# Routing of an expert layer reordered: shared expert in 11 chunks, multiplied on VectorE, list of tokens ahead of the packed words

## The chip, the cores and the metric

The kernel runs on one core of one Trainium2 chip. The metric is the device time of one execution in microseconds (us). Engines: PE is TensorE (PEld its weight loads), DVE VectorE, ACT ScalarE, POOL GpSimd, SP SyncE, which here only issues transfers.

## The reference

Four layers work on x of 4 x 256 tokens with 256 features, each on a layernorm of x, with its result added to x: latent attention, experts, rotary attention, experts. The two expert layers compute the same function, cut to what matters here:

```python
gu = x @ se_gate_up_w.T                                  # shared expert, 704 + 704 columns
shared = silu(gu[:, :704]) * gu[:, 704:] @ se_down_w.T
shared = shared * sigmoid(x @ shared_gate_w.T)
probs = softmax(x @ gate_w.T)                            # 60 experts
weights, sel = top_k(probs, 4)
# each token's 4 experts, of 176 inner columns:
# acc + cw_e * ((silu(g) * u) @ w2_e.T), with g, u = x @ w13_e.T
return shared + sparse
```

## The kernel before

All is float32. `experts` (L893) has two phases; each is a block with one program per engine, and a block ends when all five engines are done with it. The order in each program is written out by hand, with semaphores between the engines; there is no planner.

**Routing** (L975 to L1271). DVE normalizes the 8 tiles of 128 tokens (`Norm.vector`, L149; the power for 1/sqrt is POOL's, L168), PE turns them (L176), ACT copies them out (L183), SP stores the normalized rows in DRAM (L1047). PE multiplies the logits (L1095). DVE does the softmax, takes the best four (L1184, L1187), writes a one-hot of 32 x 60 columns per token row (L1190) and sums it per tile to `chosen` (L1193). PE counts with triangular matrices (L1106 to L1112). From the counts DVE derives each expert's place, fills lists of 32-token slots (L1198 to L1224), PE turns the lists to one row (L1120), and DVE makes from it `load_of` (L1239), the list of experts to load (`row_ready` lets SP issue 16 experts, 32 transfers, L953 and L954), and then `words` (L1241 to L1247), one packed integer per step that says which entries of the weight ring a step uses. Then the lists of tokens: per tile DVE writes `in_step`, `in_row` and `with_value` (L1257 to L1261), and PE adds them up in bank 3 (L1130). `ids` (L1269) lets POOL gather the first six steps' rows (L963).

Between these, PE does the first half of the shared expert, in 12 units: 6 chunks of 128 columns (704 padded to 768) x 2 halves of 512 tokens; a unit is a gate and an up product in two banks, 4 matmul instructions (L1084), which the profile shows as two entries each. 3 units come before `chosen_ready`, 4 before the lists, 3 in them (at tiles 2, 4, 6) and 2 behind them. ACT evacuates a unit with Silu and Copy (L1150, L1151), POOL multiplies the two (L1061).

**Expert steps** (L1274 to L1634). 47 steps of four slots of 32 tokens each, in 24 pairs: POOL gathers the rows of a step, PE turns them (L1395), multiplies by the experts' weights (`gate_up`, L1413 and L1418), ACT and DVE form h, PE turns it (`turn_h`, L1431) and multiplies again (`down`, L1444 and L1449); DVE and ACT copy weights for lanes 1 to 3 (L1571, L1580, L1496, L1504), ACT scales y (L1528), POOL scatters it to DRAM (L1360). A load of an expert beyond the first 16 waits for a free ring entry. The second half of the shared expert, `shared_down(t)` for 8 tiles (6 instructions each, L1381): tiles 0 and 1 ahead of the first step, tiles 2 and 3 before the last `turn_h`, tile 4 behind it, then the last `down`, then tiles 5 to 7. At the end SP loads y back (L1344), and DVE folds the four values of a token (L1619, L1622) and adds both parts to x (L1595, L1630).

## Time and profile before

| | |
|---|---|
| median of 3 runs | 908.27 us (903.81 to 911.01) |
| profiled execution, its own time | 910.1 us |
| its span, first to last instruction | 908.2 us |
| mean granted TensorE clock | 0.947 |
| busy: PE, DVE, ACT, POOL | 85%, 63%, 47%, 40% |
| first expert layer, routing | about 245 to 326 us |
| its expert steps | about 326 to 501 us |
| rotary attention | about 501 to 653 us |
| second expert layer | about 653 to 908 us |

The page's strips, 40 slices of 22.7 us each, a digit is a tenth:

```profile
PE   4989999999698969999994588878698969999993
DVE  2455565556459537777746577777569347787835
POOL 1023232222302256777730233433412347777720
PEclk9999999999969989999998699999879989999997
DMA  8500000000012928999204000000013919999106
```

In the strips the expert steps are the stretches with DMA at 9; the routing stage lies before each, with POOL at 2 or 3 and PE, DVE, and later DMA, high in turn. A matmul's end is modelled, so a busy PE is not always PE at its peak. The granted clock is in parts of 2.4 GHz; it has two levels, 1.2 and 2.4.

### The profile page before, as it was taken

What the parts mean: (1) busy time and instruction counts of PE and PEld (TensorE: products, weight loads), DVE (VectorE), ACT (ScalarE), POOL (GpSimd) and SP (SyncE); (2) the same over time, 40 slices, a digit from 0 to 9 for tenths busy, and PEclk for the clock granted to TensorE, in tenths of its full rate; (3) what the DMA queues carried; (4) which work ended last, traced back from release to release, by engine and by line L of the source; (5) the groups of instructions that cost most, each with busy time, mean ns of one, the idle gap of its engine ahead of it and who ended that gap; (6) DMA issues with size and microseconds to landing.
All of it is one profiled execution on the core that took longest, in us unless ns stands there. A gap on an engine that the chain in (4) does not pass through costs nothing. (4 is left out here: it accounts for less than half of the span.)

```text
span 908.2 us, 20997 instructions
## 1 busy us (share of the span) xinstructions
PE 771.9 (85%) x6128; PEld 468.1 (52%) x6128; DVE 570.6 (63%) x1772; ACT 430.3 (47%) x1094; POOL 364.7 (40%) x373
## 2 busy tenths in 40 slices
PE   4989999999698969999994588878698969999993
PEld 4556566665463644444463355655454544544462
DVE  2455565556459537777746577777569347787835
ACT  2355444454232127777750446556331137777740
POOL 1023232222302256777730233433412347777720
PEclk9999999999969989999998699999879989999997
DMA  8500000000012928999204000000013919999106
GB/s 310 218 1 1 1 1 1 1 1 1 1 47 66 344 78 279 385 389 393 92 8 185 1 1 2 2 1 1 1 47 115 340 36 321 392 388 384 57 2 231
DMA packets 52942, 116.39 MB, mean 128 GB/s; under 512 B 9740, under 2 KB 14794, under 8 KB 52320
## 3 DMA queue, kind: packets, MB, share of 16 engines
q1 hardware_dynamic: 43808, 98.24, 29.5%
q0 software_dynamic: 9024, 16.82, 5.4%
q8 instruction: 53, 0.87, 0.4%
q14 instruction: 57, 0.47, 0.2%
HBM read 107.40 MB, written 15.47 MB: 135 GB/s over the span
## 5 line engine op out<-in xcount | busy, mean ns | idle before, releaser
L707 POOL TENSOR_TENSOR prob<-prob,rinv 128x512 f32<-128x512 f32 (+1 forms) x128 | 105.6, 826 | 239.5 <-DVE rinv L839 239.5
L1360 POOL DMA_INDIRECT y_rows<-y,dest x94 | 103.3, 1099 | 74.0 <-ACT y L1528 51.2
L1413 PE MATMUL banks<-w,xgT 128*32 x376 | 128.6, 464 | 3.4 <-DVE lane L1571 2.4
L647 ACT ACTIVATE prob<-prob,nmax 128x128 f32<-128x128 f32 (+1 forms) x256 | 113.5, 446 | 36.9 <-DVE nmax L832 36.7
L1418 PE MATMUL banks<-lane,xgT 128*32 128x352 f32 x1128 | 130.1, 465 | 0.0
L963 POOL DMA_INDIRECT xg<-xn_rows,ids x94 | 106.9, 1137 | 40.7 <-issue 25.1
L1571 DVE COPY lane<-w 128x704 f32 x188 | 94.3, 542 | 20.3 <-issue 16.7
L1496 ACT ACTIVATE lane<-w 128x704 f32 x94 | 74.3, 791 | 49.0 <-issue 28.8
L1449 PE MATMUL banks<-lane,hTs 128*32 128x256 f32 x1128 | 97.4, 379 | 0.0
L848 DVE COPY probT<-T 128x512 f32<-128x512 f32 (+1 forms) x128 | 70.3, 550 | 43.2 <-PE T L487 42.5
L1444 PE MATMUL banks<-w,hTs 128*32 x376 | 96.2, 379 | 0.0
L1084 PE MATMUL banks<-xnT,w_se_up 128*128 128x512 f32 x192 | 93.1, 639 | 0.0
L832 DVE CUSTOM_DVE_ANT_0 prob<-S,mask 128x128 f32<-128x128 f32 (+1 forms) x256 | 80.1, 352 | 14.2 <-PE S L453 12.8
L487 PE MATMUL T<-ident,prob 128*128 128x128 f32 x384 | 63.7, 281 | 10.6 <-ACT qT L625 5.6
L1580 DVE COPY lane<-w 128x512 f32 x188 | 72.2, 425 | 0.0
L1061 POOL TENSOR_TENSOR shT<-sg,up 128x512 f32<-128x512 f32 x24 | 30.3, 1268 | 103.7 <-ACT up L1151 103.7
L487 PEld LDWEIGHTS T<-ident,prob 128*128 128x128 f32 x384 | 44.5, 142 | 40.4 <-issue 22.3
L1444 PEld LDWEIGHTS banks<-w,hTs 128*32 128x32 f32 x376 | 41.2, 110 | 45.9 <-issue 29.7
L1413 PEld LDWEIGHTS banks<-w,xgT 128*32 128x32 f32 x376 | 33.6, 109 | 59.7 <-issue 59.4
L1084 PEld LDWEIGHTS banks<-xnT,w_se_up 128*128 128x128 f32 x192 | 38.4, 206 | 44.5 <-issue 44.0
L1504 ACT ACTIVATE lane<-w 128x512 f32 x94 | 58.1, 618 | 0.0
L453 PE MATMUL S<-kT,qT 128*128 128x128 f32 (+1 forms) x256 | 52.7, 330 | 3.8 <-ACT qT L632 3.8
(188 smaller groups left out, 1378.9 us busy)
## 6 DMA issues: line engine op xcount, KB each, us to landing
w<-w_dram SPq DMA_DIRECT2D x120, 352.0 KB
w<-w_dram SPq DMA_DIRECT2D x120, 256.0 KB
w<-y_rows SPq DMA_DIRECT2D x16, 512.0 KB, 7.1
w_wq_nopeT<-wq_nopeT_dram SPq DMA_DIRECT2D x1, 2048.0 KB, 8.4
w_wo_a<-wo_a_dram SPq DMA_DIRECT2D x1, 2048.0 KB, 15.2
xn_rows<-xn SPq DMA_DIRECT2D x2, 1024.0 KB, 4.4
w_se_up<-se_up_dram SPq DMA_DIRECT2D x1, 1536.0 KB, 19.4
xg<-xn_rows,ids POOLq DMA_INDIRECT x94
```

The costliest lines, as they stand in the source:

```text
L487: last = pe.transpose(T[use.bank][:, at:at + P], prob[:, p % 4, j, kb * P:(kb + 1) * P], g["ident"][:, :])
L647: last = act.activation(prob[:, p % 4, j, 0:w], prob[:, p % 4, j, 0:w], ACT.Exp, bias=nmax[:, i, h:h + 1], scale=-1.0, accum_out=rsum[:, i ...
L707: pool.tensor_tensor(prob[:, p % 4, :, 0:w], prob[:, p % 4, :, 0:w], rinv[:, i, 2 * p:2 * p + 2].unsqueeze(2).broadcast_to([P, 2, w]), ALU ...
L832: last = dve.tensor_tensor_reduce(prob[:, p % 4, j, 0:w], S[p % 4][:, j * 256:j * 256 + w], g["mask"][:, 2 * P - w:2 * P], -1.0, 3e38, ALU ...
L963: pool.indirect_dma_start(xg[:, k % STEP_DEPTH, :], None, g["xn_dram"], bass.IndirectOffsetOnAxis(ap=ids[:, k:k + 1].bitcast(U32), axis=0) ...
L1084: last = pe.matmul(bank[up_bank(n) + s][:, :], g["se_up"][:, c, col:col + P], g["xnT"][:, c, half * 512:(half + 1) * 512], start=(c == 0), ...
L1360: pool.indirect_dma_start(g["y_dram"], bass.IndirectOffsetOnAxis(ap=dest[:, k:k + 1].bitcast(U32), axis=0), y[:, k % YD, :], None, bounds_ ...
L1413: pe.matmul(G[p % 2][0:SLOT, s, 0:2 * INTER], xgT[:, p % 2, s, c, 0:SLOT], w13[:, bass.ds(at[k], 1), c, :].rearrange("p a n -> p (a n)"), ...
L1418: last = pe.matmul(G[p % 2][rows, s, 0:2 * INTER], xgT[:, p % 2, s, c, rows], lane13[:, k % LANE_DEPTH, lane - 1, c, :], start=(c == 0), s ...
L1444: pe.matmul(Y[s][0:SLOT, 0:D], hT[:, s, c, 0:SLOT], w2[:, bass.ds(at[k], 1), c, :].rearrange("p a n -> p (a n)"), start=(c == 0), stop=(c ...
L1449: last = pe.matmul(Y[s][rows, 0:D], hT[:, s, c, rows], lane2[:, k % LANE_DEPTH, lane - 1, c, :], start=(c == 0), stop=(c == 1), tile_posit ...
L1571: last = dve.tensor_copy(lane13[:, k % LANE_DEPTH, n, :, :], w13[:, bass.ds(e, 1), :, :].rearrange("p a c n -> p (a c) n"))
```

## The change

In both expert layers: the shared gate and up columns lie without padding in 11 chunks (5 of gate, one with the last 64 gate and 64 up rows, 5 of up), so that there are 22 pieces of 2 instructions, one bank each, with four banks in turn; ACT writes silu into `shT` and the up part into `upT`, and DVE multiplies the two, 6 times 1024 columns, at the end of its routing program. `chosen` is two adds. The lists of tokens are made before the words. SP waits for the store of xn before its loads. POOL clears `xg` after the normalization. Several tiles lie in the space of the weight ring. PE runs filler matmuls (`keep_busy`) at the start of both routing stages and of the rotary attention. The shared down tiles: 0 before the last `turn_h`, 1 behind it, 2 to 7 after the last `down`; the adds to x change order.

```diff
+def keep_busy(pe, g, bank, n):
+    pe.wait_ge(g["loaded"]["count"], 16 * len(LATE))
+    for k in range(n):
+        pe.matmul(bank[:, 0:3 * P], g["ident"][:, :], g["count"][:, 0:3 * P], start=True, stop=True)
...
+                if not latent:
+                    keep_busy(pe, g, O, 3)
...
-            g["xn"] = sb("xn", [P, NT, D])
+            ring_space = w13[:, :, :, :].rearrange("p a c n -> p (a c n)")
...
+            onehot = in_ring(NT * K * E, "n e", e=E)
+            two = in_ring(NT * 2 * E, "t k e", k=2, e=E)
...
+            g["xn"] = in_ring(NT * D, "t d", d=D)
...
+            PIECES = 2 * (2 * WHOLE + 1)
+            GATES = 2 * WHOLE
+            UP_BANKS = 4
             def up_bank(n):
-                return 4 + 2 * (n % 2)
-            UNITS = 2 * SHARED_CHUNKS
+                return 4 + n % UP_BANKS
             with nc.Block() as block:
...
                     sp.wait_ge(norm.sem("xn_done"), norm.count("xn_done", NT))
                     sp.dma_start(g["xn_dram"].rearrange("(n p) d -> p n d", p=P), g["xn"][:, :, :]).then_inc(stored, 16)
+                    sp.wait_ge(stored, 16)
                     sp.wait_ge(row_ready, 1)
                     for r in range(RING):
                         load_expert(sp, r)
-                    sp.wait_ge(stored, 16)
...
                 def _(pool):
+                    norm.gpsimd(pool, g)
+                    pool.wait_ge(norm.sem("xn_done"), norm.count("xn_done", NT))
                     pool.memset(xg[:, :, :], 0.0).then_inc(cleared, 1)
-                    norm.gpsimd(pool, g)
-                    def shared_h(n):
...
-                    for n in range(UNITS - 2):
-                        shared_h(n)
-                    pool.wait_ge(ids_ready, 1)
                     pool.wait_ge(cleared, 1)
                     pool.wait_ge(stored, 16)
+                    pool.wait_ge(ids_ready, 1)
                     for k in range(STEP_DEPTH):
                         gather(pool, k)
-                    for n in range(UNITS - 2, UNITS):
-                        shared_h(n)
...
                 def _(pe):
-                    def shared_up(n):
+                    def shared_half(n, c):
                         ch, half = n // 2, n % 2
-                        if n >= 2:
-                            pe.wait_ge(gu_read, 2 * (n - 1))
-                        for s in range(2):
+                        if c == 0 and n >= UP_BANKS:
+                            pe.wait_ge(gu_read, n - UP_BANKS + 1)
+                        last = pe.matmul(bank[up_bank(n)][:, :], g["se_up"][:, c, ch * P:(ch + 1) * P],
+                                         g["xnT"][:, c, half * 512:(half + 1) * 512],
+                                         start=(c == 0), stop=(c == DC - 1))
+                        if c == DC - 1:
+                            last.then_inc(gu, 1)
+                    def shared_up(first, end):
+                        for n in range(first, end):
                             for c in range(DC):
...
+                                shared_half(n, c)
                     pe.wait_ge(g["loaded_x"], 48)
+                    keep_busy(pe, g, bank[7], 4)
                     norm.tensor(pe, g, bank[0:4])
...
-                    for n in range(3):
-                        shared_up(n)
+                    shared_up(0, 8)
...
-                    for n in range(3, EARLY):
-                        if n == 5:
...
-                        shared_up(n)
+                    shared_up(8, 11)
+                    pe.wait_ge(lists_ready, 1)
+                    for k in range(4):
+                        last = pe.matmul(bank[0][0:1, k * P:(k + 1) * P], lists[:, k:k + 1], g["ident"][:, :],
+                                         start=True, stop=True)
+                    last.then_inc(lists_turned, 1)
+                    shared_up(11, 15)
                     for t in range(NT):
-                        if t in (2, 4, 6):
-                            shared_up(EARLY + t // 2 - 1)
                         pe.wait_ge(value_ready, t + 1)
                         for k in range(K):
...
                         last.then_inc(listed, 1)
-                    for n in range(UNITS - 2, UNITS):
-                        shared_up(n)
+                        if t in (1, 3, 5):
+                            shared_half(15 + t // 4, t // 2 % 2)
+                    shared_half(16, 1)
+                    shared_up(17, PIECES)
...
-                    for n in range(UNITS):
+                    for n in range(PIECES):
+                        ch, cols = n // 2, slice((n % 2) * 512, (n % 2 + 1) * 512)
                         act.wait_ge(gu, n + 1)
-                        if n >= 2:
-                            act.wait_ge(sh_done, n - 1)
-                        act.activation(sg[:, n % 2, :], bank[up_bank(n)][:, :], ACT.Silu).then_inc(gu_read, 1)
-                        act.activation(up[:, n % 2, :], bank[up_bank(n) + 1][:, :], ACT.Copy).then_inc(gu_read, 1)
+                        if ch < WHOLE:
+                            act.activation(shT[:, ch, cols], bank[up_bank(n)][:, :], ACT.Silu).then_inc(gu_read, 1)
+                        elif ch == WHOLE:
+                            act.activation(shT[0:REST, WHOLE, cols], bank[up_bank(n)][0:REST, :], ACT.Silu)
+                            act.activation(upT[0:REST, WHOLE, cols], bank[up_bank(n)][REST:P, :],
+                                           ACT.Copy).then_inc(gu_read, 1)
+                        else:
+                            act.activation(upT[:, ch - WHOLE - 1, cols], bank[up_bank(n)][:, :],
+                                           ACT.Copy).then_inc(gu_read, 1)
...
+                    by_token = onehot[:, :, :].rearrange("p (t k) e -> p t k e", t=NT)
+                    own(dve.tensor_tensor(two[:, :, :, :], by_token[:, :, 0:2, :], by_token[:, :, 2:4, :], ALU.add))
                     with nc.allow_low_precision(reason="a sum of 0 and 1"):
-                        dve.tensor_reduce(chosen[:, :, :], onehot[:, :, :].rearrange("p (t k) e -> p t e k", t=NT),
-                                          AX, ALU.add).then_inc(chosen_ready, 1)
+                        dve.tensor_tensor(chosen[:, :, :], two[:, :, 0, :], two[:, :, 1, :],
+                                          ALU.add).then_inc(chosen_ready, 1)
...
                                       ALU.add).then_inc(row_ready, 1)
+                    own(dve.tensor_copy(place[:, :], placef[:, :]))
+                    dve.tensor_scalar(part[:, 0, :], place[:, :], P - 1, None, ALU.bitwise_and)
+                    own(dve.tensor_scalar(part[:, 1, :], place[:, :], 7, None, ALU.logical_shift_right))
+                    own(dve.tensor_copy(partf[:, :, :], part[:, :, :]))
+                    for t in range(NT):
+                        cols, d = slice(t * K, (t + 1) * K), t % LIST_DEPTH
+                        dve.tensor_tensor(in_step[:, :, :], iota[:, 0:STEPS].unsqueeze(1).broadcast_to([P, K, STEPS]),
+                                          partf[:, 1, cols].unsqueeze(2).broadcast_to([P, K, STEPS]),
+                                          ALU.is_equal).then_inc(chain, 1)
+                        step += 1
+                        if t >= LIST_DEPTH:
+                            dve.wait_ge(listed, t - LIST_DEPTH + 1)
+                        dve.tensor_tensor(in_row[:, d, :, :], iota.unsqueeze(1).broadcast_to([P, K, P]),
+                                          partf[:, 0, cols].unsqueeze(2).broadcast_to([P, K, P]), ALU.is_equal)
+                        dve.wait_ge(chain, step)
+                        dve.tensor_tensor(with_value[:, d], in_step[:, :, :].unsqueeze(1).broadcast_to([P, 2, K, STEPS]),
+                                          value[:, t].unsqueeze(3).broadcast_to([P, 2, K, STEPS]),
+                                          ALU.mult).then_inc(value_ready, 1)
+                        dve.wait_ge(value_ready, t + 1)
+                    dve.wait_ge(listed, NT)
...
+                    dve.tensor_copy(wts[:, :], bank[3][:, STEPS:2 * STEPS])
...
+                    for ch in (WHOLE, *range(WHOLE)):
+                        rows = slice(0, REST if ch == WHOLE else P)
+                        dve.wait_ge(gu_read, GATES + 2 if ch == WHOLE else GATES + 2 * (ch + 2))
+                        dve.tensor_tensor(shT[rows, ch, :], shT[rows, ch, :], upT[rows, ch, :], ALU.mult).then_inc(sh_done, 1)
...
-                return Y[0] if t < FIRST_SHARED else bank[2 + (t - FIRST_SHARED) // 2]
+                return bank[2 + t // 2]
...
-                    pe.wait_ge(sh_done, 2 * SHARED_CHUNKS)
-                    for t in range(FIRST_SHARED):
-                        shared_down(t)
+                    pe.wait_ge(sh_done, SHARED_CHUNKS)
...
-                            if k == 2:
-                                pe.wait_ge(summed, FIRST_SHARED)
                             if k >= 2:
                                 down(k - 2)
                     pe.wait_ge(h_done, pairs_before + PAIRED - 1)
-                    for t in range(FIRST_SHARED, FIRST_SHARED + 2):
-                        shared_down(t)
+                    shared_down(0)
                     turn_h(PAIRED - 1)
-                    for t in range(FIRST_SHARED + 2, FIRST_SHARED + 3):
-                        shared_down(t)
+                    shared_down(1)
                     down(STEPS - 1)
-                    for t in range(FIRST_SHARED + 3, NT):
+                    for t in range(2, NT):
                         shared_down(t)
...
-                    for t in range(FIRST_SHARED):
-                        add_shared(t)
...
-                        if t >= FIRST_SHARED:
-                            for u in both:
-                                add_shared(u)
-                        done = FIRST_SHARED + t + max(0, t - FIRST_SHARED)
                         for u in both:
                             dve.wait_ge(folded, 2 * t + 2 + u - t + 1)
-                            dve.wait_ge(summed, done + u - t + 1 if t >= FIRST_SHARED else done)
                             dve.tensor_tensor(g["x"][:, u, :], g["x"][:, u, :], yk[:, u, 0, :], ALU.add).then_inc(summed, 1)
+                        for u in both:
+                            dve.wait_ge(summed, 2 * t + u - t + 1)
+                            add_shared(u)
...
-    se_up = np.zeros((D, 2, SHARED_CHUNKS * P), np.float32)
-    se_up[:, :, 0:704] = x["ffn_se_gate_up_w"].T.reshape(D, 2, 704)
+    gate_rows, up_rows = x["ffn_se_gate_up_w"].T.reshape(D, 2, SHARED_ROWS).transpose(1, 0, 2)
+    se_up = np.concatenate([gate_rows, up_rows[:, WHOLE * P:], up_rows[:, 0:WHOLE * P]], axis=1)
```

The lists of tokens stand at their new place, with the unchanged statements of `empty`, `dest` and `ids` cut; behind them follow the statements of the words, unchanged, and then the multiplications.

## Rows read from the trace of the kernel before

**Rows 1.** Busy time by stretch, first expert layer: stretch, length, PE, PEld, DVE, ACT, POOL, PEclk, DMA share, GB/s.

```profile
250.00:261.20 11.20, 10.51 (x49) 10.11 (x49) 1.97 (x7) 2.39 (x4) 0.00 (x0) 0.50 0.28 94
...
290.00:312.00 22.00, 19.21 (x78) 11.40 (x76) 15.86 (x29) 3.25 (x6) 4.25 (x4) 0.92 0.96 328
```

**Rows 2.** Timeline (start, duration, engine, line, operation): phase starts and logits.

```profile
246.65 0.69 DVE L159 TENSOR_SCALAR ln_var<-ln_mv 128x8 f32<-128x8 f32 x1
...
247.42 1.64 POOL L168 TENSOR_TENSOR ln_rstd<-ln_var,halves 128x8 f32<-128x8 f32 x1
...
249.98 3.65 PE L176 MATMUL banks<-ident,xn 128*128 128x128 f32 x16 [5.25 <-DVE xn L162]
...
254.31 7.08 PE L1095 MATMUL banks<-w_gate,xnT 128*128 128x61 f32 x32 [0.69 <-ACT xnT L183]
...
502.20 0.17 DVE L159 TENSOR_SCALAR ln_var<-ln_mv 128x8 f32<-128x8 f32 x1
...
661.88 4.63 PE L1095 MATMUL banks<-w_gate,xnT 128*128 128x61 f32 x32 [0.69 <-ACT xnT L183]
```

**Rows 3.** Busy time of one microsecond, logits of the second expert layer.

```profile
664.00:665.00 1.00, 1.00 (x9) 1.00 (x9) 0.00 (x0) 0.00 (x0) 0.00 (x0) 0.80 0.00 0
```

**Rows 4.** Timeline, first layer: choice of the experts, DVE and PE.

```profile
262.80 0.66 DVE L1173 TENSOR_TENSOR lgs<-lg,small 128x480 f32<-128x480 f32 x1
...
271.59 3.47 DVE L1193 TENSOR_REDUCE chosen<-w 128x480 bf16<-128x1920 f32 x1
...
275.12 0.38 PE L1106 MATMUL banks<-chosen,tri_ones 128*128 128x480 bf16 x1 [1.39 <-DVE chosen L1193]
...
276.28 7.11 PE L1084 MATMUL banks<-xnT,w_se_up 128*128 128x512 f32 x16
```

**Rows 5.** Timeline: the same copy of 128x32 twice, and POOL beside the second.

```profile
263.49 0.18 DVE L1174 COPY value<-w_count 128x32 f32<-128x32 f32 x1
...
274.93 1.26 POOL L1061 TENSOR_TENSOR shT<-sg,up 128x512 f32<-128x512 f32 x1 [2.15 <-ACT up L1151]
...
274.98 1.25 DVE L1195 COPY value<-top 128x32 f32<-128x32 f32 x1
```

**Rows 6.** Timeline, first layer: load list, words, token lists.

```profile
287.70 0.19 DVE L1239 CUSTOM_DVE_ANT_0 load_of<-row,freed 1x88 uint16<-1x88 uint16 x1
...
289.29 1.25 DVE L1247 SCALAR_TENSOR_TENSOR words<-last_run,packed 1x47 int32<-1x47 f32 x1
...
291.20 0.35 DVE L1257 TENSOR_TENSOR in_step<-w_count,partf 128x188 f32<-128x188 f32 x1
...
301.45 1.92 PE L1130 MATMUL banks<-with_value,in_row 128*128 128x94 f32 x16
...
303.21 3.63 PE L1084 MATMUL banks<-xnT,w_se_up 128*128 128x512 f32 x8
...
314.33 0.23 DVE L1269 TENSOR_SCALAR ids<-dest 128x47 int32<-128x47 int32 x1
```

**Rows 7.** Timeline, first layer: end of the routing stage, by engine.

```profile
316.09 0.33 SPq L954 DMA_DIRECT2D w<-w_dram  x1
...
323.28 2.49 POOL L1061 TENSOR_TENSOR shT<-sg,up 128x512 f32<-128x512 f32 x2
...
326.78 1.09 PE L1395 MATMUL banks<-ident,xg 128*128 128x128 f32 x4 [6.07 <-PEq L1043]
```

**Rows 8.** Timeline, first layer: start and end of the expert steps.

```profile
327.66 6.55 PE L1381 MATMUL banks<-w_se_down,shT 128*128 128x256 f32 x24
...
336.98 0.48 PE L1413 MATMUL banks<-w,xgT 128*32 x1 [1.01 <-DVE lane L1571]
...
468.92 5.45 PE L1381 MATMUL banks<-w_se_down,shT 128*128 128x256 f32 x24
...
490.91 0.87 DVE L1595 SCALAR_TENSOR_TENSOR x<-banks,small,x 128x256 f32<-128x256 f32 x2
```

**Rows 9.** Timeline: projection at the start of the rotary attention.

```profile
508.55 3.11 PE L420 MATMUL Q<-w_w_rot,xs 128*128 128x512 f32 x4
```

72 lines of the change are left out of this document (23 added, 49 removed).

## The prediction

> **What bounds the kernel now.** The page's busy shares hide the matter, because the two expert layers each have a routing stage in which the engines take turns. So I read the time by stretches first, then the routing stage of the first expert layer engine by engine, in order of time, and last its ends: what lets PE go on. In the stretch from 250 to 261.2 PE is busy 10.5 of 11.2 us, but at a granted clock of 0.50, the lower of its two levels; from 290 to 312 it is busy at 0.92 while the DMA queues are full [rows 1]. I write R for the moment at which the load list is ready, 287.70 + 0.19 = 287.9 us [rows 6]. It splits the stage: before R a serial chain of small DVE steps that needs PE three times; after R three things in parallel, SP issuing 32 weight loads, DVE and PE making the token lists, POOL gathering. The transposes of the next phase start at 326.8 = R + 38.9, when PE has idled 6.07 us [rows 7]. SP was through at 316.4 = R + 28.5, and POOL's sixth gather at 323.28; the last two shared multiplications on POOL, to 325.8, close the phase [rows 7]. The second expert layer repeats all of it.
>
> **Start of the routing stage (A).** The memset of xg goes behind the normalization. Now ln_var takes 0.69 us beside it, against 0.17 for the same shape in the rotary phase, and POOL takes up the power only at 247.42 [rows 2]: 0.5 us back per layer. Before the transposes come four filler matmuls of 384 columns. A 512-column one takes 7.11 / 16 = 0.44 us, two entries each [rows 4], so the fillers are 8 x 0.33 = 2.7 us, and PE idles 5.25 us there [rows 2]: they cost nothing. What they give hangs on the clock. The transposes now take 3.65 us at the lower clock; at the upper one DVE's eight xn would pace them, about 2.4: 1.3 us back. The logit matmuls take 7.08 us in the first layer and 4.63 in the second, which had the upper clock for part of them [rows 2]; all at the upper clock would be 3.5. I take 4.7 for both: 2.4 back in the first layer, 0 in the second, since the row at 664 shows the clock falling in the middle of the logits with PE at a busy share of 1.00 [rows 3]. [...]
>
> **Choice (B).** The strided reduction of 3.47 us becomes two adds of 960 and 480 elements; 480 take 0.66, so 1.2 + 0.66 = 1.9 and 1.6 us off DVE, and 0.3 more as no POOL multiplication stands beside it [rows 4, 5]. But PE now has eight pieces (32 entries, 32 x 0.44 = 14.1 us) ahead of the count, where it had 24 entries and waited 1.39 us for DVE [rows 4]. The logits end at 261.4, chosen at 275.1: 13.7 later. After the change chosen would be ready 11.8 later, PE after 14.1 at the upper clock, and some 2 more if the shared matmuls start at the lower one, as they do in both layers now. So the gain is turned over: counted comes 0.4 us later, at worst 3, and I take 1.6. Between count and R nothing changes but 0.3 us of POOL beside DVE; of PE's work there, 7 pieces and the lists' transposes, 7 x 1.76 + 1.0 = 13.3 us, all but its end was there before. R thus moves by 0.5 + 1.3 + 2.4 - 1.6 + 0.3 = 2.9 us in the first layer and about 1.1 (without the logits, and 0.6 better in B, where the cold start is already in the row) in the second: **4.0 together**, with ends at 0 (worst clock) and 9 (upper clock throughout).
>
> **From R to the next phase (C).** The words leave the path: from R to 290.54 is 2.65 us, 1.0 of it the last step beside POOL (1.25 us) [rows 5, 6]. The first in_step starts at R + 0.8, not at 291.20 = R + 3.3 [rows 6]. A tile is three DVE steps of 188, 512 and 376 elements; the first takes 0.35 [rows 6], the others by the 480-element row some 0.7 and 0.55: 1.6 us. PE needs 1.92 us for two tiles and 0.88 for the half piece now between them: 2.8 against DVE's 3.2, where now it needs 1.92 + 3.63 = 5.5 and DVE waits [rows 6]. So the last tile's values are out at R + 0.8 + 12.8 = 13.6, ids 1.0 (PE) and 0.7 (three steps) later at R + 15.3; now they are there at 314.56 = R + 26.7 [rows 6]. Three followers then compete for the end:
> POOL: ids to the sixth gather is 323.28 - 314.56 = 8.7 us [rows 6, 7], so R + 24.0, and nothing follows.
> DVE: wts and words 1.9, six multiplications of 1024 elements at some 1.25 (double the 480-element row, less the fixed part): R + 24.7. But the last waits for the last piece: PE at R + 14.6 has 5.5 pieces of 1.76, R + 24.3, ScalarE 0.6, and 1.25: R + 26.2.
> SP: its last issue ends at R + 28.5 as now [rows 7], in full. Its added wait on the store of xn is over before R; behind it stand only the loads.
> SP becomes the end. With the 1.0 us that now lies between POOL's end and the transposes, the next phase starts at R + 29.5 instead of 38.9: **9.4 us per layer, 18.8 in all**. It is the firmest term, since R + 28.5 is read and the two others have 2 to 4 us of room. The gathers land amid full queues, but steps 0 and 1 need only the first two, issued at about R + 16 and 12 us before they are wanted.
>
> **Start of the expert steps (D).** Two shared tiles (6.55 us, 24 entries) leave the front [rows 8]. Behind them DVE was waiting, and the second gate_up at 336.98 waited for its copy. Without them DVE's copies come some 4.5 us earlier. But PE, idle again before this phase, would enter the first gate_up at the lower clock: the two shared tiles took 6.55 us here and 5.45 at the end of the phase [rows 8], that is, they did the warming. Two gate_ups at half speed cost 2 to 4 us more. From there on POOL's gathers and scatters follow at a fixed rate, so the steps keep what is won at their start. Ends: 4.5 and -1 per layer; I take 0.5, **1 in all**, nearer the low end because each start of a phase with a row here begins at the lower level.
>
> **Tail of the steps (E).** Only one shared tile, not two, stands ahead of the last transposes of h: 5.45 / 2 = 2.7 us earlier for the last y, its scatter and the loads of y_rows [rows 8]. PE's eight tiles then end 5.4 - 2.7 = 2.7 us later than now, still ahead of DVE's adds, which come behind the y_rows loads. In the first layer DVE works through these adds without a pause, and the pair that had no shared add gets one, 0.87 us [rows 8]; in the second a wait for y_rows takes it. 2.7 - 0.8 + 2.7 = **4.6**.
>
> **Rotary start (F).** Three fillers before its transposes, in PE's idle time; at the lower clock they take 3.9 us, and may push the transposes by 0.3. If the clock is up in time, the transposes gain 1.3 and the projection (3.11 us for four entries at the lower clock, 1.75 at the upper [rows 4, 9]) 1.3. **1.2**, between -0.3 and 2.6.
>
> **Sum.** 4.0 + 18.8 + 1 + 4.6 + 1.2 = 29.6 us, from the profiled execution's 910.1 to 880.5. That one is 1.8 above the median of the three runs, 908.27; taken from the median it is 878.7, and I predict 878.
>
> **Rivals.**
> 1. *The clock stays up.* If fillers and denser pieces keep PE at the upper level through logits and shared matmuls, R gains 9 in both layers together, D 5, F 2.6: 29.6 + 5 + 4 + 1.4 = 40, about 868. Against it: the fall at 664 with PE busy. 0.17.
> 2. *Gathers and multiplications block each other.* A copy of 32 values takes 0.18 us alone and 1.25 beside a POOL multiplication that ends as it ends [rows 5]. The change lays six two-input DVE multiplications of 1.25 us beside six gathers. If each gather waits out one, POOL ends at R + 24.0 + 7.5 = R + 31.5, 3 us behind SP, in both layers, and the first steps get their rows late: 884 to 886. The Trainium skill (SBUF — State Buffer, section "SBUF: two separate sides") says that the pair of ports shared by DVE and GpSimd is held exclusively for a whole instruction; the copy's row agrees for a multiplication on POOL, and no row here shows it for a gather against a multiplication on DVE. For it: the copy. Against it: a lock can also let two short things alternate. 0.15.
> 3. *PE stays at the lower clock (slower).* The chain needs 15 pieces and the counts before the first list. If single-bank pieces with a ScalarE read between them kept the clock at 0.50 through the stage, 22 pieces would take 77 us instead of 39 per layer: the count 14 us late, the seven pieces behind it 12, the end 10 more than the 2 us of room: 36 per layer against some 14 won, and the kernel at 930 to 950. It decides from a lower-clock share of about half of the stage on. Against it: the 16 and 32 entries in a row that run at 0.44 now, with the same ScalarE reads between [rows 4]. 0.02.
> 4. *The change does less than it says:* the end after R is not what holds the next phase, because the first steps wait for weights that are then still landing (queues at 0.96 from R + 2 to R + 24 [rows 1]). C gives half: 888. 0.08.
> The forecast itself: 0.58.
>
> **Range and chances.** The forecast's own range is 872 to 884 (B and D at their ends). Towards rival 1 I go to 868, towards rivals 2 and 4 to 889. Within 1% (899 to 917) needs two terms to fail together, 0.04; slower, rival 3, 0.02; 1% is about what a measurement of this kernel can tell. Faster 0.94.
>
> **What would show it.** Right: SP's last load issue within 1 us of the phase's end, and no POOL multiplication; R to the next transposes 29 to 30 us; DVE no longer waiting for the list matmuls (L1130); PE late at chosen, so that the wait of 1.39 us is gone and the matmul of the counts follows a piece directly; first gate_up entries at 0.6 us; the last transposes of h behind one shared tile. Wrong: gathers above 2 us beside the multiplications (rival 2), a granted clock near 1 in the first 20 us of the stage (rival 1), or waits of ScalarE and DVE for w_ready in the first ten steps (rival 4).

## The result, and the profile after

The changed kernel takes **879.29 us** (median of 4 runs, 877.24 to 880.78), against 906.54 (903.81 to 911.01) for the kernel before: a ratio of 0.9696, 95% interval 0.9664 to 0.9728. The forecast was 878, between 868 and 889. The sum came out; several of its terms did not. Between the medians the gain is 27.3 us, where the forecast, which started from 908.27, had 30.3. The two profiled executions differ by 33.0 us of span (908.2 to 875.2), and the marks that the prediction used cut that difference into pieces. R is the end of the load list, as there. The kernel before was profiled a second time (span 903.9), which shows what of a difference is only the run.

```
stretch                                before  before   after   forecast of
                                               again            the difference
start to bn_aggr, layer 1              245.97  243.81  243.04    0
bn_aggr to R, layer 1 / 2        (A,B) 41.9/40.0 37.9/39.9 39.9/36.6  -4.0 both
R to next phase, layer 1 / 2     (C)   38.9/38.7 40.0/38.7 34.2/33.5  -18.8 both
next phase to first scatter, 1/2 (D)   16.9/17.7 17.2/17.7 13.4/13.9  -1 both
first scatter to rotary / end    (E)   157.7/158.2 159.1/158.4 155.3/156.1 -4.6 both
rotary bn_aggr to layer 2's      (F)   152.2   151.1   149.3    -1.2
```

Term C came to about half of its forecast (9.9 instead of 18.8), and D to seven times its forecast (7.4 instead of 1). A single profile does not fix E and F to better than 1 to 2 us: E alone lies between 155.1 and 157.6 in the kernels below that load their weights as the changed one does.

The timeline of the kernel after, first expert layer, from the norm to the load list (start, duration, engine, line, operation; in brackets the idle time before it and what ended it); these lines answer to [rows 2, 4, 6]:

```profile
243.19 2.82 PE L193 MATMUL banks<-w_count,ident 128*128 128x384 f32 x8 [1.40 <-PEq L352]
246.43 2.59 PE L178 MATMUL banks<-ident,w 128*128 128x128 f32 x16 [0.42 <-DVE w L164]
249.71 4.59 PE L1112 MATMUL banks<-w_gate,xnT 128*128 128x61 f32 x32 [0.69 <-ACT xnT L185]
...
264.21 1.16 DVE L1213 TENSOR_TENSOR w<-w 128x960 f32<-128x960 f32 x1
265.40 0.66 DVE L1215 TENSOR_TENSOR chosen<-w 128x480 bf16<-128x480 f32 x1
...
270.48 0.37 PE L1122 MATMUL banks<-chosen,tri_ones 128*128 128x480 bf16 x1
271.83 0.22 DVE L1220 TENSOR_SCALAR padded<-banks 128x60 int32<-128x60 f32 x1 [5.68 <-PE banks L1128]
...
282.76 0.19 DVE L1261 CUSTOM_DVE_ANT_0 load_of<-row,freed 1x88 uint16<-1x88 uint16 x1
```

Transposes of 2.59 us and logits of 4.59 are the forecast's 2.4 and 4.7. The adds take 1.16 and 0.66, as worked out. But `chosen` is ready at 266.06 and PE reaches the count at 270.48, 4.4 us later, still busy with its eight pieces; VectorE idles 5.68 us.

The end of the same stage, beside [rows 7]:

```profile
296.96 0.19 DVE L1286 TENSOR_SCALAR ids<-dest 128x47 int32<-128x47 int32 x1
298.72 0.23 DVE L1295 SCALAR_TENSOR_TENSOR words<-last_run,packed 1x47 int32<-1x47 f32 x1
298.88 5.75 DVE L1301 TENSOR_TENSOR shT<-shT,upT 64x1024 f32<-64x1024 f32 x5
299.72 5.79 POOL L974 DMA_INDIRECT xg<-xn_rows,ids  x1 [0.31 <-issue]
305.81 1.00 POOL L974 DMA_INDIRECT xg<-xn_rows,ids  x1 [0.30 <-issue]
306.50 1.23 DVE L1301 TENSOR_TENSOR shT<-shT,upT 128x1024 f32<-128x1024 f32 x1 [1.88 <-ACT upT L1170]
310.21 1.00 POOL L974 DMA_INDIRECT xg<-xn_rows,ids  x1 [0.31 <-issue]
311.65 0.33 SPq L965 DMA_DIRECT2D w<-w_dram  x1
316.92 0.53 POOL L1383 MEMSET h<- 128x512 f32 x1 [5.71 <-POOLq L1065]
317.11 1.09 PE L1424 MATMUL banks<-ident,xg 128*128 128x128 f32 x4 [11.28 <-PEq L1065]
```

The ids come at R + 14.2 (forecast 15.3), SP's last issue ends at R + 29.0 (forecast 28.5). Two things were not in the sum. The second gather lasts 5.79 us, through five multiplications (5.93 in the second layer), so that the sixth ends at R + 28.3 instead of 24.0. And the next phase starts not 1.0 but 5.9 us behind POOL's last gather (5.3 in the second layer), and 5.1 behind SP.

The start of the expert steps, beside [rows 8]:

```profile
319.14 1.09 PE L1424 MATMUL banks<-ident,xg 128*128 128x128 f32 x4 [0.94 <-DVE xgT L1583]
321.05 0.79 PE L1442 MATMUL banks<-w,xgT 128*32 x1 [0.82 <-issue]
...
323.98 0.55 PE L1442 MATMUL banks<-w,xgT 128*32 x1
...
325.71 0.52 DVE L1612 TENSOR_TENSOR h<-banks,act_g 128x352 f32<-128x352 f32 x1 [1.04 <-ACT act_g L1536]
```

PE is cold, as forecast: the granted clock is 0.50 from 317 to 324, with entries of 0.79 us, 0.58 apart. But the first gate_up begins 3.9 us after the first transposes, where it began 7.8 after them before (334.58 against 326.78).

### The profile page after: what moved, and what is told of

It is laid out like the page before. It is cut to its first block and busy times, and to the rows that moved or that the text cites. A ratio compares the mean times of both kernels' runs of the same rounds, so it can differ in the third digit from the quotient of the medians.

```text
span 875.2 us, 20979 instructions
## 1 busy us (share of the span) xinstructions
PE 764.9 (87%) x6134; PEld 454.6 (52%) x6134; DVE 566.1 (65%) x1786; ACT 432.9 (49%) x1094; POOL 346.8 (40%) x349
## 5 line engine op out<-in xcount | busy, mean ns | idle before, releaser
L974 POOL DMA_INDIRECT xg<-xn_rows,ids x94 | 118.8, 1263 | 123.7 <-DVE ids L1286 93.2
L1442 PE MATMUL banks<-w,xgT 128*32 x376 | 131.8, 475 | 2.0 <-issue 2.0
L1447 PE MATMUL banks<-lane,xgT 128*32 128x352 f32 x1128 | 133.2, 476 | 0.0
L658 ACT ACTIVATE prob<-prob,nmax 128x128 f32<-128x128 f32 (+1 forms) x256 | 113.5, 446 | 36.6 <-DVE nmax L843 36.4
L1519 ACT ACTIVATE lane<-w 128x704 f32 x94 | 74.4, 791 | 57.6 <-issue 28.2
L843 DVE CUSTOM_DVE_ANT_0 prob<-S,mask 128x128 f32<-128x128 f32 (+1 forms) x256 | 80.0, 352 | 14.2 <-PE S L464 12.8
L1093 PE MATMUL banks<-xnT,w_se_up 128*128 128x512 f32 x176 | 81.1, 612 | 0.0
L1424 PE MATMUL banks<-ident,xg 128*128 128x128 f32 x188 | 32.4, 297 | 28.0 <-PEq L1065 21.9
L1093 PEld LDWEIGHTS banks<-xnT,w_se_up 128*128 128x128 f32 x176 | 33.3, 196 | 37.5 <-issue 37.5
```

The source lines that it names most:

```text
L658: last = act.activation(prob[:, p % 4, j, 0:w], prob[:, p % 4, j, 0:w], ACT.Exp, bias=nmax[:, i, h:h + 1], scale=-1.0, accum_out=rsum[:, i ...
L843: last = dve.tensor_tensor_reduce(prob[:, p % 4, j, 0:w], S[p % 4][:, j * 256:j * 256 + w], g["mask"][:, 2 * P - w:2 * P], -1.0, 3e38, ALU ...
L974: pool.indirect_dma_start(xg[:, k % STEP_DEPTH, :], None, g["xn_dram"], bass.IndirectOffsetOnAxis(ap=ids[:, k:k + 1].bitcast(U32), axis=0) ...
L1093: last = pe.matmul(bank[up_bank(n)][:, :], g["se_up"][:, c, ch * P:(ch + 1) * P], g["xnT"][:, c, half * 512:(half + 1) * 512], start=(c == ...
L1442: pe.matmul(G[p % 2][0:SLOT, s, 0:2 * INTER], xgT[:, p % 2, s, c, 0:SLOT], w13[:, bass.ds(at[k], 1), c, :].rearrange("p a n -> p (a n)"), ...
L1447: last = pe.matmul(G[p % 2][rows, s, 0:2 * INTER], xgT[:, p % 2, s, c, rows], lane13[:, k % LANE_DEPTH, lane - 1, c, :], start=(c == 0), s ...
```

## The experiments

Each kernel is the changed one with the edit shown. Times are medians of 4 runs; the ratio is to the kernel before, which ran beside it. Each median also holds what the clock did in its runs, 3.4 us for each routing stage in which it fell (experiment 6), so the readings rest on stretches of the profiles.

**1. No multiplications.** The lines L1298 to L1301 are gone, and PE's wait for `sh_done`; the kernel leaves the shared expert's product out of its output.

> The eleven-chunk kernel without VectorE's six multiplications of the shared expert (L1298 to L1301) and TensorE's wait for them; the shared expert's product is left out of the output. In the changed kernel the second gather of a layer took 5.79 and 5.93 us beside these multiplications, where the others take 1.0 to 1.5, and the phase ended 5.0 us after SP's last issue. Theory 1 (gathers and multiplications block each other, and the phase ends only when POOL's late gathers have landed): the second gather takes 1.0 to 1.3, the sixth is issued 5 us earlier, and the next phase's first transposes (L1424) start about 30 us after load_of instead of 34; 4 to 5 us per layer, 868 to 871 us in all. Theory 2 (the phase ends when the sixteen weight loads that SP has issued have landed, whatever POOL does): the second gather is short, but the transposes still start at 33.5 to 34.2 us after load_of, and the time stays within 1 us of 879. A third way, that the multiplications also cost TensorE time in the tail, is worth 0 to 1 us here.

Measured: 868.8 us, ratio 0.9549 (0.9502 to 0.9595). The timeline at the end of the stage:

```profile
299.70 1.00 POOL L974 DMA_INDIRECT xg<-xn_rows,ids  x1 [0.31 <-issue]
304.91 1.00 POOL L974 DMA_INDIRECT xg<-xn_rows,ids  x1 [0.30 <-issue]
310.28 0.33 SPq L965 DMA_DIRECT2D w<-w_dram  x1
311.40 0.53 POOL L1379 MEMSET h<- 128x512 f32 x1 [5.49 <-POOLq L1065]
```

The second gather falls from 5.79 to 1.00, and the next phase starts at R + 28.7 in both layers. The forecast's 29.5 is near to that, but not for its reason: SP's last issue ends at R + 27.8 in the first layer and 27.1 in the second, and the phase does not follow it. It still follows POOL's last gather, by 5.7 and 5.9 us. The busy table of the same kernel (stretch, length, five engines, granted clock, DMA share, GB/s) settles what the phase waits for:

```profile
308.00:311.40 3.40, 0.00 (x0) 0.00 (x0) 0.00 (x0) 0.00 (x0) 0.00 (x0) 0.83 1.04 385
311.40:314.00 2.60, 1.46 (x6) 1.12 (x7) 0.69 (x1) 1.45 (x2) 1.07 (x2) 0.50 1.05 394
```

The next phase begins at 311.4 with the queues as full behind it as ahead of it: it does not wait for the weights. Theory 2 is refuted.

**2. Four gathers in the stage,** two behind the memset of h.

```diff
-                    for k in range(STEP_DEPTH):
+                    for k in range(4):
                         gather(pool, k)
...
+                    for k in range(4, STEP_DEPTH):
+                        gather(pool, k)
                     for p in range(PAIRED + 2):
```

> POOL issues four of its six gathers in the routing phase and the other two (2.3 us) at the start of the expert steps, behind the memset of h. Theory 1 (the phase ends when POOL's gathers have landed): POOL's last issue is 2 us earlier, and the phase ends 2 us earlier, with the first transposes at 32 after load_of, 3 to 4 us in all over both layers, less what the steps lose by later gathers. Theory 2 (the phase ends when the weight loads have landed): the transposes stay at 33.5 to 34.2, and the time is 879 to 881.

Measured: 874.02 us, ratio 0.9624 (0.9593 to 0.9655). The second gather is still held (5.63), the fourth ends at R + 25.6, and the next phase starts at R + 30.9, 5.3 behind it. The phase moved with POOL's last gather.

**3. Eight loads in the stage.**

```diff
-                    for r in range(RING):
+                    for r in range(8):
                         load_expert(sp, r)
...
-                    for r in range(RING - IN_FLIGHT):
+                    for r in range(8 - IN_FLIGHT):
                         confirm_expert(sp, r)
-                    for r in range(RING, E):
+                    for r in range(8, E):
```

> SP issues the weights of eight experts in the routing phase instead of sixteen, and the other eight at the start of the expert steps. SP's last issue then comes about 14 us after load_of. Theory 1 (POOL's gathers set the end, held by the multiplications and by the full queues): the second gather stays at 5.8 us, but all land at once in emptier queues, and the transposes start 29 to 30 us after load_of; a gain of 4 per layer, if the later weights do not stall the steps. Theory 2 (the loads in flight set the end): the same or earlier, since they have landed long before. What tells the theories apart here is the size: with the queues empty the end is left to POOL's sixth gather (27.3 after load_of) plus about 2. If the steps are short of weights the gain is lost again behind the phase as DMA-bound waits of the first gate_up entries: rival 879 to 885.

Measured: 869.93 us, ratio 0.9587 (0.9558 to 0.9615). Timeline, then the busy table:

```profile
296.96 5.79 POOL L974 DMA_INDIRECT xg<-xn_rows,ids  x1 [0.31 <-issue]
307.44 0.99 POOL L974 DMA_INDIRECT xg<-xn_rows,ids  x1 [0.31 <-issue]
310.74 0.52 POOL L1383 MEMSET h<- 128x512 f32 x1 [2.30 <-POOLq L1065]
```

```profile
304.00:311.00 7.00, 0.08 (x1) 0.11 (x2) 0.97 (x1) 0.00 (x0) 3.79 (x5) 0.80 0.20 60
```

The lock is unchanged, the sixth gather still ends at R + 28.2, but with the queues at a share of 0.20 POOL is through 2.30 us behind it instead of 5.71. So POOL's time at the end of its block is the landing of its own gathers, and the weights lengthen it by sharing the queues; the packets below show the same. From R to the next phase this saves 3.4 and 3.0 us. The rest of the 9.4 us between the medians is in the profile mostly the clock, which did not fall in this first layer.

**4. The old reduction** for `chosen` in place of the two adds.

```diff
-                    own(dve.tensor_tensor(two[:, :, :, :], by_token[:, :, 0:2, :], by_token[:, :, 2:4, :], ALU.add))
-                        dve.tensor_tensor(chosen[:, :, :], two[:, :, 0, :], two[:, :, 1, :],
-                                          ALU.add).then_inc(chosen_ready, 1)
+                        dve.tensor_reduce(chosen[:, :, :], onehot[:, :, :].rearrange("p (t k) e -> p t e k", t=NT),
+                                          AX, ALU.add).then_inc(chosen_ready, 1)
```

> The changed kernel with the old single strided reduction for `chosen` in place of the two adds. Step B said that the adds are worth 1.9 us on VectorE per layer, but that TensorE with eight pieces is late: it reached the count 4.4 us after `chosen` in the changed kernel. Theory 1 (TensorE sets the count's start): the time stays within 1 us of 879 and the idle time of VectorE before `padded` falls from 5.7 to about 3.8. Rival (the adds are on the path): 1.9 per layer, 883.

Measured: 877.98 us, ratio 0.9662 (0.9629 to 0.9695), no slower than with the adds. The reduction takes 3.47 us again, and the idle time before `padded` is 3.88 instead of 5.68: it was taken out of a wait. In the first layer R comes 39.89 us after bn_aggr, against 39.91.

**5. Five pieces ahead of the count.**

```diff
-                    shared_up(0, 8)
+                    shared_up(0, 5)
...
-                    shared_up(8, 11)
+                    shared_up(5, 8)
...
-                    shared_up(11, 15)
+                    shared_up(8, 12)
...
-                            shared_half(15 + t // 4, t // 2 % 2)
-                    shared_half(16, 1)
-                    shared_up(17, PIECES)
+                            shared_half(12 + t // 4, t // 2 % 2)
+                    shared_half(13, 1)
+                    shared_up(14, PIECES)
```

> TensorE runs five pieces of the shared expert ahead of the count instead of eight, then three, four, the halves between the lists, and eight behind them. In the changed kernel `chosen` was ready at 266.06 and the count's first matmul ran at 270.48, behind eight pieces of 1.72 us. Theory 1 (B: the count starts late by TensorE's own queue, and what follows moves with it): the count starts 4.2 us earlier, load_of and the ids too, and since POOL's gathers set the end of the phase, the next phase starts about 4 us earlier in both layers: 871. With TensorE busy 51.4 of 52.0 us between 254 and 306, the last piece still ends near 305.8. Rival: the lists wait for TensorE instead, at L1134 or L1142, because the same pieces now stand between them; then load_of moves by less than 2 us and the time is 877 to 880.

Measured: **867.06 us**, ratio 0.9573 (0.9548 to 0.9598), below the changed kernel by 12 us. Timeline:

```profile
265.62 0.38 PE L1122 MATMUL banks<-chosen,tri_ones 128*128 128x480 bf16 x1 [3.17 <-DVE chosen L1215]
294.95 2.37 POOL L974 DMA_INDIRECT xg<-xn_rows,ids  x1 [0.31 <-issue]
302.41 1.00 POOL L974 DMA_INDIRECT xg<-xn_rows,ids  x1 [0.30 <-issue]
306.88 1.23 DVE L1301 TENSOR_TENSOR shT<-shT,upT 128x1024 f32<-128x1024 f32 x1 [2.21 <-ACT upT L1170]
308.94 0.52 POOL L1383 MEMSET h<- 128x512 f32 x1 [5.53 <-POOLq L1065]
```

More than was expected, because two things come together. PE now waits for `chosen`. And the multiplications, no longer all ready when the ids are, come one at a time as ScalarE delivers their pieces, so the second gather lasts 2.37 us and not 5.79. From bn_aggr to the next phase it takes 65.8 us, against 74.1 in the changed kernel, some 3.4 of which are the clock (experiment 6). Without those, two stages together gain about 8: 65.8 and 66.9 us, against 70.8 and 70.1 in experiment 11, where the clock did not fall. And the early PE has a price of its own: behind its wait of 3.17 us the granted clock is 0.50 from 266.8 to 270.2, and from 649.1 to 655.9 in the second layer.

**6. No fillers.** Both calls of keep_busy are gone.

> The eleven-chunk kernel without the filler matmuls of keep_busy (seven before each norm's transposes, six in the rotary layer). Theory 1 (steps A and F of the prediction): the transposes take 3.65 again and the logits 7.08 in the first expert layer, as before the change; rotary loses 1.2; 879.3 + 1.3 + 2.4 + 1.3 + 1.2 = 885.5. Rival: it is unbroken work of TensorE that makes the granted clock fall at 252.5 us, which the fillers bring forward; without them the clock holds at full speed during the first shared pieces, which gives back up to 3 us per layer: 880 to 882.

Measured: 884.14 us, in a wide scatter (877.36 to 890.37), ratio 0.9786 (0.9742 to 0.9829). By the medians the fillers are worth 4.9 us, near to theory 1. The profile does not bear its terms out. It is of the fastest of the four runs, and there the logits take 3.78 us in both layers, not 7.08; only the transposes run at the lower clock (0.50 from 246.0 to 249.4, and likewise in the second layer). From bn_aggr to the count's first matmul it takes 24.86 us in both layers, against 24.08 with fillers and the clock up (experiments 3, 8 and 11): 0.8 per layer. The rotary layer takes 150.6 instead of 149.3, 1.3 us, the size of step F; but with fillers it takes 148.9 to 149.6 in nine profiles and 151.0 and 147.6 in two more, so that one profile does not settle it. The three slower runs had a mean granted clock of 0.955 to 0.964, the profiled one 0.968; where they lost it is in no trace. What the fillers are worth in all stays open.

The view across all kernels with eight pieces and fillers tells what the clock does. From bn_aggr to the count's first matmul, a stage takes either 27.4 us or 24.1 to 24.6: 27.4 in 9 of the 16 stages profiled, among them both of experiments 1, 4 and 7, neither of 3 and 11. In the long ones the granted clock is 0.66 to 0.69 from 254 to 262 in the first layer, in the short ones 1.00, at a busy share of 1.00 in both. In the changed kernel's own trace:

```profile
250.00:261.20 11.20, 11.20 (x43) 7.15 (x43) 5.38 (x28) 3.76 (x6) 0.00 (x0) 0.70 0.22 74
...
252.00:253.00 1.00, 1.00 (x9) 1.00 (x9) 0.00 (x0) 0.00 (x0) 0.00 (x0) 0.74 0.32 106
```

The clock falls in the middle of the logits, with PE busy in all but 1.1 of the nine microseconds before it. The kernel before does it too in its second expert layer, in both profiles (logits of 4.63 and 4.61 us). In its first expert layer the clock fell earlier, at 248.2 and 247.1 us, while PE was idle ahead of the transposes, and came back at 265.2 in the first profile, where the logits took 7.08 us [rows 2], and at 250.6 in the second, where they took 3.78 and R came 4.0 us sooner after bn_aggr.

**7. Two shared tiles at the front of the steps,** done once more, with the tail unchanged.

```diff
                     pe.wait_ge(sh_done, SHARED_CHUNKS)
+                    for t in range(2):
+                        for c in range(SHARED_CHUNKS):
+                            rows = slice(0, REST if c == WHOLE else P)
+                            pe.matmul(Y[0][:, t * D:(t + 1) * D], shT[rows, c, t * P:(t + 1) * P], g["se_down"][rows, c, :],
+                                      start=(c == 0), stop=(c == SHARED_CHUNKS - 1))
```

> The changed kernel, with the down projection of two shared tiles (24 matmuls) done once more behind the first turn_x, where the kernel before had them, into a bank that nobody reads. It measures what the two tiles cost at the front alone: the prediction said 0.5 us per layer (their time is given back because TensorE is cold behind them otherwise), while the first scatter came 3.56 and 3.83 us sooner after the first transposes in the changed kernel. Theory 1 (the tiles stand in front of the second turn_x and of the first gate_up, and cost their 6.5 us less 3 that was waited anyway): first transposes to first scatter goes from 13.4 to about 17, 886.5 in all. Rival (as predicted, cold TensorE gives it back): 13.9 to 14.4, 880 to 881; the 3.6 us then come from something else in the phase, such as VectorE's freed additions.

Measured: 888.82 us, ratio 0.9819 (0.9795 to 0.9844), 9.5 us more than the changed kernel. Timeline:

```profile
316.75 1.09 PE L1424 MATMUL banks<-ident,xg 128*128 128x128 f32 x4 [10.82 <-PEq L1065]
317.63 7.58 PE L1491 MATMUL banks<-w_se_down,shT 128*128 128x256 f32 x24
325.14 0.66 PE L1424 MATMUL banks<-ident,xg 128*128 128x128 f32 x4
325.73 0.48 PE L1442 MATMUL banks<-w,xgT 128*32 x1
```

The entries behind them are warm (0.48 instead of 0.79), as the forecast said, and it helps little: the first gate_up starts 5.0 us later, the first scatter 4.8 and 4.1 us later (18.1 and 18.0 after the first transposes). Theory 1 holds.

**8. Multiplications behind the gathers.** The lines that declare `tick` and `issued` are cut here; STEP_DEPTH is 6.

```diff
-                    for k in range(STEP_DEPTH):
+                    for k in range(6):
                         gather(pool, k)
+                        if k == 5:
+                            pool.memset(tick[:, :], 0.0).then_inc(issued, 1)
...
+                    dve.wait_ge(issued, 1)
                     for ch in (WHOLE, *range(WHOLE)):
```

> VectorE's multiplications wait until POOL has issued its six gathers (a small memset behind the sixth tells it). Theory 1 (the two block each other, whoever is first keeps the other out; POOL's end sets the phase): the second gather takes 1.0 to 1.3, the sixth ends 7.8 us after the first began, the multiplications run 7.0 us behind it, the next phase's first transposes are at 30.5 to 31 after load_of, as late as the multiplications end, instead of 34: 3 us per layer, 873. Rival (the phase only ends some 5 us after the last work on POOL and VectorE alike): no gain, 878 to 880.

Measured: 871.94 us, ratio 0.9617 (0.9579 to 0.9654). Timeline:

```profile
297.13 1.00 POOL L974 DMA_INDIRECT xg<-xn_rows,ids  x1 [0.31 <-issue]
302.36 1.00 POOL L974 DMA_INDIRECT xg<-xn_rows,ids  x1 [0.30 <-issue]
303.50 6.89 DVE L1306 TENSOR_TENSOR shT<-shT,upT 64x1024 f32<-64x1024 f32 x6 [7.29 <-POOL tick L1088]
310.67 0.53 POOL L1388 MEMSET h<- 128x512 f32 x1 [7.21 <-POOLq L1067]
```

The same work in the other order: all gathers at 1.0, the multiplications at full speed, and the next phase 0.28 us behind the last of them, at R + 30.6. From R on that is 3.6 us in the first layer and 3.3 in the second (30.3 against 33.5), which is all but 0.5 of the 7.4 between the medians.

**9. Six pieces and eight loads.** As experiment 5 with shared_up(0, 6) and (6, 8), and the edit of experiment 3.

> Six pieces ahead of the count, two before the lists are turned, then as with five, and SP issues eight experts' weights in the routing phase and eight in the steps. With five pieces TensorE stood idle 3.2 us before `chosen` came; the sixth ate VectorE's gathers of the last multiplication, which ended 1 us before the phase. Theory (TensorE's queue of pieces is now the floor of the phase, POOL's gathers land in empty queues): the phase ends 63.5 to 64.5 us after bn_aggr instead of 65.8 with five pieces; 862 to 865. Rival 1 (the two gains are one and the same wait, POOL's end, and the multiplications of the last pieces set the end now): within 1 us of 867. Rival 2 (weights late in the steps): 867 to 870.

Measured: 866.61 us, ratio 0.9575 (0.9540 to 0.9610): the same as five pieces alone, as rival 1 had it. Timeline:

```profile
303.03 0.99 POOL L974 DMA_INDIRECT xg<-xn_rows,ids  x1 [0.30 <-issue]
307.49 1.23 DVE L1301 TENSOR_TENSOR shT<-shT,upT 128x1024 f32<-128x1024 f32 x1 [2.21 <-ACT upT L1170]
309.00 0.53 POOL L1383 MEMSET h<- 128x512 f32 x1 [4.98 <-POOLq L1065]
```

The last multiplication now ends the stage (308.72, the phase 0.28 later), and it waits for ScalarE and PE's last piece. From bn_aggr the stage takes 65.2 us in both layers, 0.6 and 1.7 less than with five pieces; here PE did not wait so long for `chosen`, and the granted clock stayed at 1.00 up to the last pieces in both layers. The steps behind it, from the first scatter on, take 157.0 and 157.1 instead of 155.5 and 156.2. That would fit rival 2, but up to 157.6 us were measured with all sixteen loads in the stage, so it is not shown.

**10. Five pieces with the old reduction.** Experiments 4 and 5 together.

> Five pieces ahead of the count, with the single strided reduction for `chosen` in place of the two adds. With eight pieces the adds were worth nothing that could be measured (878.0 against 879.3), because TensorE was late. Theory (step B's 1.9 us of VectorE is real and is paid as soon as TensorE waits for `chosen`): the count starts 1.6 to 1.9 us later than with five pieces and the adds; 3.2 to 3.8 in all, 870.5. Rival: POOL's gathers then meet the multiplications at another phase and give it back: 867.

Measured: 871.21 us, ratio 0.9635 (0.9596 to 0.9674), 4.1 over five pieces with the adds.

```profile
263.88 3.40 DVE L1213 TENSOR_REDUCE chosen<-w 128x480 bf16<-128x1920 f32 x1
267.33 0.58 PE L1122 MATMUL banks<-chosen,tri_ones 128*128 128x480 bf16 x1 [4.73 <-DVE chosen L1213]
```

PE waits 4.73 us instead of 3.17: the adds' 1.6 us count as soon as PE is early. The medians' 4.1 are less certain: the four runs lie between 867.62 and 874.62 us, the two intervals touch, and in the profile's second layer the clock fell in the logits.

**11. All rows in the mixed chunk.** POOL clears its rows 64 to 127, and the down projection takes slice(0, P).

> The changed kernel, in which the shared down projection takes the mixed chunk with all 128 rows (64 of them zero, cleared by POOL) instead of 64 rows. The 72 entries of the tail took 0.25 us each in the changed kernel, 0.224 in the kernel before, which had six full chunks. Theory (the 64-row chunk switches TensorE to another tile and costs each time): the tail's entries fall to about 0.225 and the tail and the end of the first expert layer shorten by 1.5 to 2.4 each: 875 to 876. Rival (the entry time comes from something else, such as the memory that is read): 0.25 again, 879 to 880.

Measured: 876.12 us, ratio 0.9688 (0.9650 to 0.9727). The last six tiles, PE's timeline, first of the changed kernel, then of this one:

```profile
851.26 17.96 PE L1410 MATMUL banks<-w_se_down,shT 128*128 128x256 f32 x72
```

```profile
848.38 15.81 PE L1412 MATMUL banks<-w_se_down,shT 128*128 128x256 f32 x72
```

The granted clock is 1.00 in both. It is 12% less time for the same 72 entries, with more rows in them. Little of it arrives: from the first scatter on, the stretches are 0.2 and 0.5 us shorter. VectorE's adds of y_rows, which wait for their loads (13.68 us in the changed kernel), end the layer. The 3 us between the medians are no measured difference: the two intervals overlap, and this profile is one of those without a fall of the clock.

**12. The kernel before, again.**

> The kernel before, unchanged, profiled a second time. Its first profile reached bn_aggr of the first expert layer at 245.97 us, the changed kernel and every variant of it at 242.9 to 243.8, though the latent layer's code is the same. Theory 1 (an accident of the first profile): 243.0 to 244.0 now. Theory 2 (something of the change acts there): 245.5 to 246.5 again. Also whether the 7.08 us of the logits repeats.

Measured: 905.81 us in one run. bn_aggr at 243.81, logits 3.78 and 4.61: theory 1. 2.2 of the 2.9 us that the changed kernel seemed to gain in the latent layer were an accident of the first profile.

The stages against each other, from R, first layer. The trace also holds the DMA packets of POOL's queue; the second column is the end of the last one of the gathers.

```
                     sixth gather    its rows   last multi-   SP's last   next phase
                     (2: fourth)     landed     plication     issue
                     ends                       ends          ends
changed kernel       28.3            32.9       24.8          29.0        34.2
1 no multiplications 23.1            27.5       -             27.8        28.7
2 four gathers       25.6            29.7       24.8          27.9        30.9
3 eight loads        28.2            29.7       24.8          14.0        30.7
5 five pieces        25.3            29.8       30.0          27.6        31.0
8 mult. behind       23.1            27.6       30.1          27.4        30.6
9 six and eight      25.2            26.6       29.9          14.0        30.4
```

## Why the prediction was right, and where it was not

**A and B, start and choice: -4.0 forecast, -5.5 in the first profiles.** Both terms hold luck. The clock makes one stage 3.4 to 4 us longer or shorter by itself, in either kernel. Between stages without a fall, layer 1 goes from 37.9 to 36.6: 1.4 us, of which the fillers are 0.8 by the one profile of experiment 6. The fillers do not keep the clock up through the logits, as [rows 3] had said. In B the forecast saw that eight pieces would take more than the adds gave back; it did not say that this was the thing to mend. The adds were worth nothing in the changed kernel (experiment 4) and 1.6 us at the count with five pieces (experiment 10), and the three pieces themselves 12 us between the medians, some 8 of them without the clock (experiment 5).

**C, from R on: the failed step.** "SP becomes the end. With the 1.0 us that now lies between POOL's end and the transposes, the next phase starts at R + 29.5", and "it is the firmest term". The ids, SP's last issue and PE's last piece came within 1.5 us of where they were put (R + 14.2, 29.0 and 22.9). Missing were 4.7 and 4.0 us, from two causes, each of which would have been harmless alone (28.3 + 1.0, or 23.1 + 5.7). First the lock, rival 2 of the prediction, which had a chance of 0.15: POOL's second gather was held through five multiplications. The rule cited there (the Trainium skill, SBUF — State Buffer, section "SBUF: two separate sides") agrees with the 5.79 against 1.00 us of experiment 1 in that the gather has to wait. The wait was not for one whole instruction, as the rule says, but for five, and it ended 0.9 us after the last of them. That the two meet at their ports is not shown by any run; what the runs show is that the one holds the other back. The rival priced it as one multiplication for each gather, R + 31.5; in fact one gather waited for five, one for half a microsecond beside the sixth, and the others went free: R + 28.3. Second, the 1.0 us between POOL and the next phase was read off a kernel in which POOL's last work was a multiplication [rows 7]. Behind a gather it is 5.3 to 6.0, because POOL's DRAIN does not end before the rows have landed (R + 32.9), and they land amid full queues, 4.6 us after the gather's own end. In the kernel before they landed 1.4 us after it, at R + 36.8, with the queues emptying, and POOL's multiplications, to R + 37.9, hid it. The prediction had even said that these rows were not needed for 12 us, and so that they cost nothing: steps 0 and 1 do not need them, but the block's end does. Without the lock, the next phase starts at R + 28.7 (experiment 1), 0.8 before the forecast, and by POOL's landing, not by SP: the number would have been right by luck.

**D, start of the steps: a size off the other way.** 7.4 instead of 1. The prediction put 4.5 us of gain against 2 to 4 of cold entries. The gain is the tiles' whole place ahead of the second turn_x, some 5 us at the first gate_up (experiment 7), and the cold costs five entries at 0.58 us apart instead of 0.29, 1.5 us.

**E, tail:** 4.6 forecast, 4.5 measured in the first profiles, 6.2 against the second profile before. The last six tiles take 17.96 us instead of the 16.4 that the earlier rate gives, but VectorE's adds end the layer.

**F, rotary:** 1.2 forecast; 1.3 by the one profile of experiment 6. The stretch fell by 2.9 and 1.8 against the two profiles before, so something else of up to 1.5 us may be in it, which no run took apart.

So 878 against 879.3 is a right sum of wrong parts: C gave 8.9 less, D 6.4 more, A with B 1.5 more and F 1.6 more, and 2.2 of the 2.9 us at the start were no gain at all. That the misses cancelled was luck. The rivals: 1 (clock up) did not come, though single stages do it; 3 (clock down) neither, the granted clock is 1.00 from 259.3 to the last piece; 4 (weights late) did not, since the steps behind the first scatter got no longer.

## What to carry to other kernels

What lies between two phases must be read for the engine that will be last after the change, not for the one that is last now: 0.3 to 1.0 us behind a computation and 5 to 6 behind gathers were both true of the same barrier. Where gathers and two-input multiplications come ready together, let the shorter queue go first, or let the multiplications come one at a time. And when one engine is made faster ahead of a wait, the work that was put under the wait on the other engine has to shrink with it: five pieces instead of eight were worth some 8 us, nearly as much as the largest of the change's own steps, 9.9.

## What the runs showed of the hardware

- Two-input fp32 multiplications on VectorE that follow each other without a pause hold back a gather's issue on POOL until 0.9 us after the last of them: 5.79 us over five, 2.37 over two, 1.00 with none. In experiment 5 a pause of 0.14 us before the third let the gather through.
- POOL left a block 5.1 to 5.8 us after its last gather with the DMA queues near a share of 1.0, and 2.1 and 2.3 us after it at 0.2, each time 0.9 to 1.3 us after the gather's last packet. Weight loads that SP had issued did not hold the block's end at all.
- TensorE's granted clock fell during the logit matmuls at a busy share of 1.00, in 9 of 16 stages of the same code: 27.4 against 24.1 us.
- A 64-row chunk among 128-row ones costs more than the zeros it saves: 0.250 against 0.220 us for each of the 72 entries, which is 0.18 us for each of the twelve narrow ones.
